# A Mamba and mixture-of-experts layer on one core: up biases by VectorE, free banks for the last output, du products one step earlier, and a new order within the steps

### What is the reference?

```python
xn = layernorm(x)
# Mamba: d_inner 512, 16 states, 4 taps
xz = xn @ in_proj_w.T                      # x_in, z
x_in = silu(causal_depthwise_conv(x_in, conv_w) + conv_b)
delta_in, B, C = split(x_in @ x_proj_w.T, (512, 16, 16))
delta = softplus(delta_in @ dt_proj_w.T + dt_proj_b)
h = exp(delta * A) * h + delta * B * x_in  # over the 1024 tokens, for each of 16 states
y = (h . C) + D * x_in
mamba = (y * silu(z)) @ out_proj_w.T
# mixture: 32 experts, 8 of them for each token, 256 -> 128 -> 256
w = top8(sigmoid(xn @ Wr + br)), scaled to the sum 1
shared = (silu(xn @ Wg_s + bg_s) * (xn @ Wu_s + bu_s)) @ Wd_s + bd_s
routed = sum_e w[e] * ((silu(xn @ Wg[e] + bg[e]) * (xn @ Wu[e] + bu[e])) @ Wd[e] + bd[e])
out = x + mamba + shared + routed
```

### What does the change do?

The product that wrote the up bias of a pair's experts into p_gu is gone. Instead one product ahead of the steps makes a table up_bias with one column for each tile, and VectorE's second operation of a pair becomes two, one for each tile, which add the column and multiply by the gated half. The output of the last chunk no longer goes through the bank p_side, one piece after another: its bias and shared products are issued ahead of the last steps' ends into both banks p_gu, the transposes of y go through the two banks p_u in turn, and the projection follows for each block of 128. The two du products stand at the end of step 14 in place of steps 15.1 and 15.2, and the transposes of du one place earlier in step 15. GpSimd does its table work and keep_h before the 8 row DMAs and before the adds of a step. ScalarE and TensorE have a few places in a step exchanged, and SHARE spreads the pairs a little otherwise over the steps of a chunk. Not shown: new names of semaphores, router tiles placed in z_gate in place of tiles of their own, small exchanges in the preamble, the shape of waits on hid (it now counts two for a pair).

```diff
@@ -44,7 +44,7 @@
 ALL_STEPS = CHUNKS * NS
 SPREAD_PER_STEP = 8
 FIRST_MOE = 38
-SHARE = (8, 7, 8, 8, 8, 8, 8, 8, 8, 8, 7, 8, 8, 8, 8, 8)
+SHARE = (8, 7, 6, 8, 8, 8, 8, 8, 10, 6, 8, 5, 8, 8, 8, 8)
 GU_COLS = 4 * NI
 W_COLS = GU_COLS + DM
 W_RING = 6
...
@@ -262,15 +261,15 @@
             (6, 2): [("pre", "xnT1")], (6, 3): [("pre", "wT")], (7, 1): [("pre", "x0")], (7, 2): [("pre", "x1")],
             (7, 3): [("pre", "x2")], (8, 1): [("pre", "x3")], (10, 3): [("pre", "bc")], (11, 1): [("pre", "bcT")],
             (11, 3): [("pre", "dt0")], (12, 1): [("pre", "dt1")], (12, 3): [("pre", "dt2")],
-            (13, 2): [("pre", "dt3")], (15, 3): [("pre", "duT0")], (15, 4): [("pre", "duT1")],
-            (15, 5): [("pre", "duT2")], (15, 6): [("pre", "duT3")],
+            (13, 2): [("pre", "dt3")], (15, 2): [("pre", "duT0")], (15, 3): [("pre", "duT1")],
+            (15, 4): [("pre", "duT2")], (15, 5): [("pre", "duT3")],
         }
         SHIFT = {"post": -1, "own": 0, "pre": 1}
 
         def kinds_of(c):
 
             kinds = set()
-            if c >= 1:
+            if 1 <= c < CHUNKS:
                 kinds.add("post")
             if 0 <= c < CHUNKS:
                 kinds.add("own")
@@ -495,7 +494,7 @@
 
             table = {
                 (3, 1): [("post", add_out(0))], (4, 2): [("post", add_out(1))], (8, 1): [("pre", gate_x(0))],
-                (8, 2): [("pre", gate_x(1))], (9, 1): [("pre", gate_x(2))], (9, 2): [("pre", gate_x(3))],
+                (9, 1): [("pre", gate_x(1))], (9, 2): [("pre", gate_x(2)), ("pre", gate_x(3))],
                 (12, 2): [("pre", softplus_rest(0))], (13, 1): [("pre", softplus_rest(1))],
                 (13, 2): [("pre", softplus_rest(2))], (14, 1): [("pre", softplus_rest(3))],
             }
@@ -546,6 +545,13 @@
                 add_tile(2 * q)
                 add_tile(2 * q + 1)
 
+            def add_last_out(half):
+                pool.wait_ge(S["last_out"], half + 1)
+                pool.wait_ge(S["added0"], 16 * adds_before_out[CHUNKS - 1, half])
+                first = (CHUNKS - 1) * T + 2 * half * P
+                target = io["out"][first:first + 2 * P, :].rearrange("(t p) d -> p t d", p=P)
+                pool.dma_start(target, o_tok[half], accum_op=ALU.add).then_inc(S["added0"], 16)
+
             def add_odd_sum():
                 pool.wait_ge(S["added0"], 16 * adds_before_odd)
                 pool.wait_ge(S["added1"], 16 * adds[1])
...
@@ -582,18 +588,18 @@
             softplus_rest(3)(0)
             for n in range(ALL_STEPS):
                 c, s = divmod(n, NS)
+                beside(table, c, s, 1)
                 if n >= 1 and (n - 1) // NS % 2 == 0:
                     keep_h(n - 1)
+                spread_some(n)
                 if down_pair(n - 1, 1) is not None:
                     add_pair(down_pair(n - 1, 1))
-                beside(table, c, s, 1)
                 if down_pair(n, 0) is not None:
                     add_pair(down_pair(n, 0))
-                spread_some(n)
                 beside(table, c, s, 2)
             add_odd_sum()
-            add_out(0)(CHUNKS - 1)
-            add_out(1)(CHUNKS - 1)
+            add_last_out(0)
+            add_last_out(1)
 
         @block.scalar
         def _(act):
@@ -754,15 +760,15 @@
                 (4, 1): [("own", tanh_z(0))], (4, 2): [("own", tanh_z(1))], (4, 3): [("own", tanh_z(2))],
                 (5, 1): [("own", tanh_z(3))], (5, 2): [("own", shared_tanh)], (6, 1): [("pre", take_xnT(0))],
                 (6, 2): [("pre", take_xnT(1))], (6, 3): [("pre", take_wT)], (7, 1): [("pre", take_x(0))],
-                (7, 2): [("pre", take_x(1))], (7, 3): [("pre", take_x(2)), ("pre", tanh_conv(0))],
-                (8, 2): [("pre", take_x(3)), ("pre", tanh_conv(1))], (9, 1): [("pre", tanh_conv(2))],
-                (9, 2): [("pre", tanh_conv(3))], (10, 3): [("pre", take_bc)], (11, 1): [("pre", take_bcT)],
-                (11, 3): [("pre", take_dt(0))], (12, 1): [("pre", softplus_exp(0)), ("pre", take_dt(1))],
-                (12, 2): [("pre", softplus_exp(1))], (12, 3): [("pre", take_dt(2))],
-                (13, 1): [("pre", softplus_exp(2))], (13, 2): [("pre", take_dt(3))],
+                (7, 2): [("pre", take_x(1)), ("pre", tanh_conv(0))], (7, 3): [("pre", take_x(2))],
+                (8, 2): [("pre", take_x(3)), ("pre", tanh_conv(1))],
+                (9, 2): [("pre", tanh_conv(2)), ("pre", tanh_conv(3))], (10, 3): [("pre", take_bc)],
+                (11, 1): [("pre", take_bcT)], (11, 3): [("pre", take_dt(0))],
+                (12, 1): [("pre", take_dt(1)), ("pre", softplus_exp(0))], (12, 2): [("pre", softplus_exp(1))],
+                (12, 3): [("pre", take_dt(2))], (13, 1): [("pre", softplus_exp(2))], (13, 2): [("pre", take_dt(3))],
                 (13, 3): [("pre", softplus_exp(3))], (14, 2): [("pre", softplus_ln)],
-                (15, 3): [("pre", take_duT(0))], (15, 4): [("pre", take_duT(1))], (15, 5): [("pre", take_duT(2))],
-                (15, 6): [("pre", take_duT(3))],
+                (15, 2): [("pre", take_duT(0))], (15, 3): [("pre", take_duT(1)), ("pre", take_duT(2))],
+                (15, 5): [("pre", take_duT(3))],
             }
 
             def make_uT(n, t):
@@ -786,6 +792,10 @@
                 wait(act, S["scan"], m - 1)
                 act.activation(decay_sb[:, g % 2, :], delta[c % 2][:, g, :], ACT.Exp, scale=a_neg[:, s * G + g:s * G + g + 1])\
                    .then_inc(S["decay"], 1)
+
+            def keep_bias():
+                act.wait_ge(S["bias_made"], 1)
+                act.activation(up_bias[:, :], p_gu[1][:, 0:TILES], ACT.Copy).then_inc(S["bias_kept"], 1)
 
             def gate(q):
                 act.wait_ge(S["gu"], q + 1)
@@ -861,25 +871,25 @@
                 make_uT(0, t)
             make_decay(0, 0)
             make_decay(0, 1)
+            keep_bias()
             for n in range(ALL_STEPS):
                 c, s = divmod(n, NS)
                 more = n + 1 < ALL_STEPS
                 within = more and s < NS - 1
                 late, early = gu_pair(n - 1, 1), gu_pair(n, 0)
-                if within:
-                    make_uT(n + 1, 0)
                 if late is not None:
                     gate(late)
                 if late is not None and late + 1 < PAIRS:
                     take_xg(late + 1)
+                if within:
+                    make_uT(n + 1, 0)
                 make_decay(n, 2)
                 if within:
                     make_uT(n + 1, 1)
+                    make_uT(n + 1, 2)
+                beside(table, c, s, 1)
                 if down_pair(n - 1, 1) is not None:
                     take_down(down_pair(n - 1, 1))
-                if within:
-                    make_uT(n + 1, 2)
-                beside(table, c, s, 1)
                 make_decay(n, 3)
                 if early is not None:
                     gate(early)
@@ -894,19 +904,23 @@
                     take_down(down_pair(n, 0))
                 if within:
                     make_decay(n + 1, 1)
+                if gu_pair(n + 1, 0) == 0:
+                    take_xg(0)
                 beside(table, c, s, 3)
                 beside(table, c, s, 4)
-                if gu_pair(n + 1, 0) == 0:
-                    take_xg(0)
+                beside(table, c, s, 6)
                 beside(table, c, s, 5)
-                beside(table, c, s, 6)
                 if more and not within:
                     for t in range(TT):
                         make_uT(n + 1, t)
                     make_decay(n + 1, 0)
                     make_decay(n + 1, 1)
-            for s, place_no in sorted(table):
-                beside(table, CHUNKS, s, place_no)
+            for half in range(2):
+                act.wait_ge(S["last_filled"], half + 1)
+                if half == 0:
+                    act.wait_ge(S["du"], 2 * CHUNKS)
+                    act.wait_ge(S["added0"], 16 * (adds_before_out[CHUNKS - 2, 1] + 1))
+                act.activation(scratch[:, half, :], p_gu[half][:, :], ACT.Copy).then_inc(S["last_out"], 1)
 
         @block.vector
         def _(dve):
@@ -1160,9 +1174,9 @@
                 (4, 3): [("own", gate_z(2))], (5, 1): [("own", gate_z(3))], (5, 2): [("own", shared_silu)],
                 (5, 3): [("own", shared_times_up)], (7, 2): [("pre", convolve(0))], (8, 1): [("pre", convolve(1))],
                 (8, 2): [("pre", convolve(2))], (9, 1): [("pre", convolve(3))],
-                (12, 1): [("pre", softplus_back(0))], (12, 3): [("pre", softplus_back(1))],
+                (12, 1): [("pre", softplus_back(0))], (13, 1): [("pre", softplus_back(1))],
                 (13, 2): [("pre", softplus_back(2))], (14, 1): [("pre", softplus_back(3))],
-                (14, 3): [("pre", softplus_sum)], (15, 1): [("pre", delta_x(0))], (15, 2): [("pre", delta_x(1))],
+                (14, 3): [("pre", softplus_sum), ("pre", delta_x(0)), ("pre", delta_x(1))],
             }
 
             def scan(n, g):
```

(110 more changed lines are left out.)

### Where does the old version spend its time?

The page is one execution under the profiler, slowest core; times in us unless marked ns, Lnnn a source line. Parts: engine busy times, 40 slices in busy tenths (PEclk is TensorE's granted clock), DMA queues, the critical chain, the costliest instruction groups (busy, mean ns, idle before and its releaser), DMA issues.

```text
span 1859.0 us, 30204 instructions
## 1 busy us (share of the span) xinstructions
PE 1601.1 (86%) x9676; PEld 1233.0 (66%) x9676; DVE 1322.5 (71%) x1894; ACT 1177.5 (63%) x2114; POOL 913.4 (49%) x789
## 2 busy tenths in 40 slices
PE   5847765886689998999989999899998999889985
PEld 2315543753476777877778777888778787687864
DVE  5866856787768866678666786767776577766793
ACT  1427745675567767577665777657776586765770
POOL 2135778777872553345533455434454345633440
PEclk8878978897789998999989999999999999999997
DMA  6248333443334766778666777778767777766872
GB/s 206 79 151 292 113 116 107 128 133 115 107 108 117 170 157 152 154 166 182 148 149 151 174 171 160 159 152 180 166 146 178 149 153 170 168 139 148 184 144 53
DMA packets 249592, 278.74 MB, mean 150 GB/s; under 512 B 99115, under 2 KB 201996, under 8 KB 248460
## 3 DMA queue, kind: packets, MB, share of 16 engines
q1 hardware_dynamic: 189260, 187.89, 37.2%
q0 software_dynamic: 60176, 88.94, 24.0%
HBM read 178.19 MB, written 107.05 MB: 153 GB/s over the span
## 4 chain that ended last, share of the span: by engine, by line
PE 53%; POOL 14%; issue 12%; DVE 9%; DMA 5%; ACT 5%; SPq 1%; POOLq 0%; DVEq 0%; ACTq 0%
PE p_gu L1524 11%; POOL slot_store L512 9%; PE p_u L1497 7%; PE p_h L1485 7%; PE p_xd L1536 5%; DVE h L1177 4%; PE p_side L1381 3%; DMA out_y<-y_rows,token_of 3%; PE p_side L1440 3%; PE p_side L1370 3%; PE p_xd L1506 3%; PE p_gu L1516 2%; DVE y L1187 2%; PE p_side L1346 1%; POOL sp_back L479 1%
## 5 line engine op out<-in xcount | busy, mean ns | idle before, releaser
L540 POOL DMA_INDIRECT out_y<-y_rows,token_of x144 | 226.5, 1573 | 571.0 <-ACT y_rows L806 501.2
L787 ACT ACTIVATE decay_sb<-delta,a_neg 128x512 f32<-128x512 f32 x512 | 365.9, 717 | 116.1 <-DVE h L1177 115.4
L1497 PE MATMUL p_u<-ident,u_area 128*128 128x128 f32 x2048 | 328.8, 287 | 102.9 <-DVE h L1177 75.1
L1177 DVE TENSOR_TENSOR_SCAN h<-decay_sb,h_kept,p_u 128x512 f32<-128x512 f32 x256 | 321.8, 1272 | 130.8 <-PE p_u L1497 95.3
L1177 DVE TENSOR_TENSOR_SCAN h<-decay_sb,p_u 128x512 f32<-128x512 f32 x256 | 306.5, 1212 | 144.4 <-PE p_u L1497 102.8
L1497 PEld LDWEIGHTS p_u<-ident,u_area 128*128 128x128 f32 x2048 | 254.0, 147 | 192.1 <-DVE h L1177 73.9
L778 ACT ACTIVATE u_area<-du,bcT 128x512 f32<-128x512 f32 x512 | 356.1, 712 | 0.3
L1187 DVE SCALAR_TENSOR_TENSOR y<-p_h,bcT,y 128x512 f32<-128x512 f32 x512 | 355.0, 735 | 1.3 <-PE p_h L1485 0.9
L1485 PE MATMUL p_h<-ident,h 128*128 128x128 f32 x2048 | 311.1, 286 | 27.4 <-DVE y L1187 25.9
L1524 PE MATMUL p_gu<-area 128*128 128x128 f32 x2304 | 304.2, 283 | 0.8 <-DMA area<-in_expert_w 0.8
L512 POOL DMA_INDIRECT slot_store<-row_ring,slot_of x256 | 258.2, 1008 | 75.1 <-issue 75.1
(11 more groups left out here) (172 smaller groups left out, 1788.7 us busy)
## 6 DMA issues: line engine op xcount, KB each, us to landing
area<-in_expert_w SPq DMA_DIRECT2D x288, 384.0 KB, 4.2
row_ring<-slot_store SPq DMA_DIRECT2D x144, 256.0 KB, 4.6
x_row<-row_store SPq DMA_DIRECT2D x8, 580.0 KB, 6.5
slot_store<-spare_row SPq DMA_DIRECT2D x1, 4640.0 KB, 17.8
row_ring<-row_store SPq DMA_DIRECT2D x8, 580.0 KB, 4.8
w_col<-slot_store SPq DMA_DIRECT2D x288, 0.5 KB
odd_sum<-spare_row SPq DMA_DIRECT2D x1, 4224.0 KB, 36.0
area<-in_x SPq DMA_DIRECT2D x8, 512.0 KB, 4.9
```

The lines of the kernel that those rows point to most:

```text
L540: pool.indirect_dma_start((io["out"], odd_sum)[j][:, :], bass.IndirectOffsetOnAxis(ap=token_of[:, k, j:j + 1].bitcast(U32), axis=0), y_row ...
L787: act.activation(decay_sb[:, g % 2, :], delta[c % 2][:, g, :], ACT.Exp, scale=a_neg[:, s * G + g:s * G + g + 1])\
L1177: dve.tensor_tensor_scan(h[n % 2][:, g, :], decay_sb[:, g % 2, :], p_u[g % 2][:, :], initial, ALU.mult, ALU.add).then_inc(S["scan"], 1)
L1497: mm = pe.transpose(p_u[g % 2][:, t * P:(t + 1) * P], u_area[:, slot, g * P:(g + 1) * P], ident[:, :])
```

### How long did it take before?

| what | value |
|---|---|
| time, median of 3 runs | 1857.15 us |
| lowest and highest | 1853.41 and 1860.2 us |
| profiled execution: its time, and its span | 1860.82 us, 1859.0 us |
| TensorE busy | 1601.1 us, 86% of the span |
| VectorE busy | 1322.5 us, 71% |
| ScalarE busy | 1177.5 us, 63% |
| GpSimd busy | 913.4 us, 49% |
| mean granted clock of TensorE, of full speed | 0.933 |
| chain that ended last, by engine | PE 53%, POOL 14%, issue 12%, DVE 9%, DMA 5%, ACT 5% |

### Faster or slower?

Change in run time: -3.2%.

| | before | after |
|---|---|---|
| time, median (before and after of the same chip) | 1858.68 us | 1800.32 us |
| ratio of the times | | 0.9679, 95% interval 0.9639 to 0.9719 |
| span of the profiled execution | 1859.0 us | 1799.6 us |
| TensorE busy | 1601.1 us | 1565.5 us |
| VectorE busy | 1322.5 us | 1345.0 us |

The kernel is 58 us faster. The two spans differ by 59.4 us: 5.9 ahead of the expert stage, 51.5 in it and 2.0 behind it. The 5.9 us are hardly more than the spread of single traces: the kernel before with nothing but the new SHARE, which does the same work up to that stage, reached it at 579.3 us, 4.3 us earlier than the kernel before.

The account below looks back on a forecast made before the run. TensorE, busy 194.42 of 200 us, was taken to set the pace while the experts run; 24 + 10 + 12 + 12 = 58 us off 1857 gave 1799, predicted as 1800 us, 8 times in 10 between 1770 and 1832.

Parts of the forecast that it names:

- The removed bias product: Expert stage, TensorE: one of two bias products dropped from 144 pairs, about 0.24 us each, 35 us; 24 us counted.
- The order within the steps: Expert stage, TensorE: expert products ahead of transposes the scans need, a reason to count 24 of 35 us.
- GpSimd's table work first: Steps before the experts: ScalarE's three softplus waits, 30.7 us behind row DMAs, give back 12 us.
- The du products a step earlier: Chunk boundaries, first scan idle 8.11 us: some 1.5 us back at each of 7, 10 us.
- The end: Tail, first z_gate product to last output DMA: 11 to 12 of 23.2 us stay, 12 us go.
- The way to a slower time: Expert products ahead of u's transposes and longer VectorE pairs delay 85 steps' scans 1 us each: 1884 us; slower 0.04.

### Why the total came out as predicted and its terms did not

The prediction said 1800 us and 1800.3 us was measured. That the two agree is luck: the terms of the sum were wrong in place or in size, the largest part of the gain stood in none of them, and the errors cancelled.

The main cause of the measured gain of 58 us is the new order of work within a step, on TensorE and on GpSimd. With TensorE's order alone put back into the changed kernel it took 1817.6 in place of 1800.3 us, and with GpSimd's order put back, and the places of its products gate_x for the convolution with it, 1815.9 us; both lie outside the changed kernel's interval. With the removed product put back, and the order kept, it took only 1805.5 us, and the removed product alone brought the kernel before from 1857.8 to 1853.5 us. The new orders by themselves, in the kernel before, were not tried.

- **The removed bias product: 24 us were counted, 5 to 11 us are there.** The step that failed is its price. It was read as half of the 0.48 us which the two products show together, but one such product alone already shows as 0.37 us, so the second adds only 0.11 us. From start to start the step to the next product is 0.415 us with two and 0.303 us with one, so the product cost TensorE 0.112 us and 144 of them 16 us. The traces say the same: with the product put back, TensorE's busy time rose by 16.7 us in the expert stage. A part of it turns into waiting: undone, 12 us of the stage come back and 5 us of the whole time; done alone, 9.5 us of the stage and 4 us of the whole go. The Trainium skill, in "TensorE: Matmul & The Clock Gate", section "Back-to-back issue gap", gives a gap of 262 cycles at 2.4 GHz for an isolated matmul of 256 columns, from which 109 ns is an estimate; the 112 ns of the trace agree.
- **The order within the steps: it was counted as a loss against the product, and is most of the gain.** The prediction took a TensorE that is busy for 97% of the time to mean that only less work helps, and saw in the expert products ahead of the transposes of u a risk for the scans. In the traces of the kernels before and after, TensorE's waits for a scan fell from 17.9 us to none in the expert stage, and its whole idle time by 19.3 us. With TensorE's old order put back, 10.0 us of the waits for a scan and 46.4 of VectorE's 63.6 us of waits for the tanh of a pair returned, so the expert products ahead of the transposes fill the former and come early enough to end the latter. The other part of the waits for a scan is SHARE's: alone in the kernel before it took them to 8.8 us, and the stage grew no shorter by it (1203.2 against 1202.1 us). With the product left in and all the rest changed, 39 of the 51.5 us of the stage are already there.
- **Busy time holds clock.** The prediction took busy time for work. With the same products as before, and all the rest changed, TensorE was busy 15.5 us less in the expert stage. The granted clock stood at 1.2 GHz for 51 us of the stage in the kernel before and for 27 us in that one; at half the clock that difference of 24 us is an estimated 12 us of busy time. In the changed kernel it was 24 us. With TensorE's old order put back it was 27 us, with GpSimd's 48 us: most of the regained clock goes with GpSimd's order. Where it waited 2.89 us for down rows, the next 4.5 us ran at a mean clock of 0.62, and 8 transposes took 1.92 us; with a wait of 2.04 us in the same place they took 1.04 us. That a shorter wait keeps the clock up was read from the traces; it was not tried by itself.
- **GpSimd's table work first: right in kind, wrong in place.** The 12 us were to come from the steps ahead of the experts, where ScalarE waited 30.7 us for the softplus work behind row DMAs. That wait is 30.7 us after the change too, and putting GpSimd's order back changed nothing ahead of the experts (the first pair at 577.3 against 577.7 us). The step that failed is the path. The longest of the three waits, 14.1 us, ends at 132 us of the span, when none of those row DMAs has been issued. The other two, 8.4 and 8.2 us, end with the last two softplus pieces of a chunk. The first of these stands behind the 8 row DMAs of its step in both kernels, because GpSimd's place 1 of a step stood ahead of the row DMAs already and its place 2 stands behind them still; in the second chunk the piece starts right behind a row DMA, at 490.83 us before and at 489.86 us after. It paid in the expert stage instead, where the last softplus piece of a chunk had stood behind indirect adds: ScalarE's wait of 10.3 us for it went, and with the old order put back it was 11.2 us, each of the five boundaries took 2.6 to 5.5 us more, and the last scan started 20 us later.
- **The du products a step earlier: 10 us were counted, 4 to 7 us are there.** Putting them back moved the last scan by 7.2 us and the median by 4 us, within the noise of the median; the idle ahead of a chunk's first scan was 8.11 and is 6.20 us.
- **The end: 12 us were counted, 2 us are there in the trace.** The alternate banks did what was foreseen: 13.9 in place of 23.2 us from the first product of z_gate to the last output DMA, though the lower clock held for 12.9 of the 23.2 us. But the 8 bias and shared products, counted as done beforehand, were issued between the last scans and the last transposes of h. They ran from 1763.3 to 1772.4 us at a mean clock of 0.50, and VectorE stood idle for 8.15 us behind them. That gave back most of the 9.3 us, and most of it is the clock: in the kernel with ScalarE's old order the same products in the same place ran at full clock, VectorE stood idle for 2.76 us, and 31.0 us lay behind the last scan, 8 us less than the 39.0 us of the kernel before (30.9 to 31.1 us in four of the kernels with the new end). Why the clock falls there in one kernel and not in the other stays open. Spread over the last four steps they left no such idle, 28.5 in place of 36.8 us behind the last scan, but delayed the last scans by 3.9 us, and the kernel took 1796.2 us, not separated from 1800.3.
- **The way to a slower time**, each expert step's scans 1 us later by expert products ahead of them, did not happen: with TensorE's old order put back the expert stage took 12 us longer, not less.
- ScalarE's new order brought nothing (1793.7 us with the old one, not separated from the changed kernel), and the new spread of pairs over the steps (SHARE) 2 us in the kernel before.

Undone one at a time, the parts move the last scan by 20.0 (TensorE's order), 20.1 (GpSimd's), 11.3 (the product), 7.2 (du) and -2.1 us (ScalarE's), 56.5 us together against the measured 57.2. With SHARE's 3.2 us in the kernel before they add up to 60 us, so the parts nearly add. That sum comes from one trace of each kernel, and traces of the same work differed by 4.3 us ahead of the experts. The changed places in ScalarE's and VectorE's tables were not undone.

### What carries over to other kernels?

Price a removed matmul by the distance from its start to the next start, with it and without it, and never by the length of a short group. When one engine is nearly full, look at what stands in its queue behind a wait and could stand ahead of it: here that was worth more than less work, and closed gaps in front of it can return some clock as well. But a wait that goes is not yet time won; only the stage's length tells. Work that joins the next stage, such as the last operation of a softplus on a side engine, goes ahead of indirect DMAs of the same step that are in no hurry, and which of them it really stands behind is read from that engine's rows; and products "done beforehand" are only free if they are issued in a gap of the engine, not in front of the last results.

### What did the runs show of the hardware?

- The second of two bias products of 256 columns (64 partitions) cost 0.112 us of issue time, where one alone shows as 0.37 us in the timeline and two as 0.48 us.
- VectorE's operation on a pair split into two halves took 0.61 us for both (0.348 us each, overlapping) in place of 0.42 us. VectorE's busy time in the expert stage was 21 us above that of the kernel with the product put back (880.6 and 859.2 us), and no run shows that this cost time.
- Transposes alone kept TensorE at full clock: from 161.9 us of the changed kernel 96 of them and nothing else ran for 19.4 us, and the granted clock stayed at 1.00.
- The same 8 products at the end took 9.1 us in the changed kernel, at half clock, and 5 us in the one with ScalarE's old order, at full clock. So the end of nearly equal kernels differed by 6 us (36.8 and 31.0 us behind the last scan), more than some of the parts under study. The place of the last scan leaves that out, but it too is read from one trace.
